# Three seams between the stages of a two-layer transformer kernel are overlapped, under a new memory map

**Profile.** The page is one execution under the profiler, slowest core; times in us unless marked ns, Lnnn a source line. Parts: engine busy times, 40 slices in busy tenths (PEclk is TensorE's granted clock), DMA queues, the critical chain, the costliest instruction groups (busy, mean ns, idle before and its releaser), DMA issues.

```text
span 2430.1 us, 36038 instructions
## 1 busy us (share of the span) xinstructions
PE 2283.9 (94%) x13942; PEld 1891.2 (78%) x13942; DVE 1025.7 (42%) x2547; ACT 726.9 (30%) x1564; POOL 730.5 (30%) x634
## 2 busy tenths in 40 slices
PE   6999997889999699999999999969999997999999
PEld 5888886778888578888888888857778785888887
DVE  2323324245665533233242222168777774232221
ACT  1112110044554312121111111137666663111111
POOL 6500002334344382000730000026666665700000
PEclk9999997599999889999999999979999998999999
DMA  5200004600000031000310000020000001300000
GB/s 160 58 0 0 0 1 142 226 1 1 1 0 1 14 106 34 0 0 0 91 40 1 0 0 0 1 74 2 2 3 2 2 2 39 102 18 15 2 18 18
DMA packets 40362, 71.43 MB, mean 29 GB/s; under 512 B 5776, under 2 KB 7568, under 8 KB 40240
## 3 DMA queue, kind: packets, MB, share of 16 engines
q1 hardware_dynamic: 29216, 49.70, 6.9%
q10 hardware_dynamic: 11024, 20.06, 2.3%
HBM read 57.09 MB, written 12.65 MB: 29 GB/s over the span
## 4 chain that ended last, share of the span: by engine, by line
PE 84%; DVE 6%; issue 4%; ACT 2%; POOL 2%; DMA 1%; SPq 0%; DVEq 0%; POOLq 0%; ACTq 0%
PE ps L204 40%; PE ps L215 19%; PE ps L536 6%; PE ps L1061 3%; PE ps L1099 3%; PE ps L1084 2%; PE ps L1115 2%; PE ps L1453 2%; PE ps L1070 2%; PE ps L191 1%; PE ps L1132 1%; POOL sb_a_p L511 1%; DVE sb_a_p L1290 1%; PE ps L1450 1%; DVE sb_a_sums L831 1%
## 5 line engine op out<-in xcount | busy, mean ns | idle before, releaser
L204 PE MATMUL ps<-sb_ffn_xT_hi,sb_ffn_gate_hi 128*128 128x512 f32 (+1 forms) x704 | 277.2, 394 | 7.1 <-DVE sb_ffn_xT_lo L306 7.1
L204 PE MATMUL ps<-sb_ffn_xT_lo,sb_ffn_gate_hi 128*128 128x512 f32 (+1 forms) x704 | 276.4, 393 | 0.0
L204 PE MATMUL ps<-sb_ffn_xT_hi,sb_ffn_gate_lo 128*128 128x512 f32 (+1 forms) x704 | 276.4, 393 | 0.0
L215 PE MATMUL ps<-sb_ffn_down_hi,sb_ffn_hT_hi 128*128 128x512 f32 (+1 forms) x704 | 276.2, 392 | 0.0
L204 PE MATMUL ps<-sb_ffn_xT_lo,sb_ffn_up_hi 128*128 128x512 f32 (+1 forms) x704 | 274.3, 390 | 0.0
L204 PE MATMUL ps<-sb_ffn_xT_hi,sb_ffn_up_hi 128*128 128x512 f32 (+1 forms) x704 | 274.2, 390 | 0.0
L204 PE MATMUL ps<-sb_ffn_xT_hi,sb_ffn_up_lo 128*128 128x512 f32 (+1 forms) x704 | 274.2, 389 | 0.0
L215 PE MATMUL ps<-sb_ffn_down_hi,sb_ffn_hT_lo 128*128 128x512 f32 (+1 forms) x704 | 274.1, 389 | 0.0
L215 PE MATMUL ps<-sb_ffn_down_lo,sb_ffn_hT_hi 128*128 128x512 f32 (+1 forms) x704 | 274.1, 389 | 0.0
L264 ACT ACTIVATE sb_ffn_hT_hi<-sb_ffn_act 128x512 fp32r<-128x512 f32 (+1 forms) x176 | 111.2, 632 | 516.7 <-DVE sb_ffn_act L317 516.7
L317 DVE SCALAR_TENSOR_TENSOR sb_ffn_act<-ps,sb_ffn_act 128x512 f32<-128x512 f32 (+1 forms) x88 | 60.8, 691 | 446.7 <-PE ps L204 446.7
(11 more groups left out here) (174 smaller groups left out, 4598.9 us busy)
## 6 DMA issues: line engine op xcount, KB each, us to landing
sb_ffn_stage<-in_L_gate SPq DMA_DIRECT2D x20, 256.0 KB, 2.7
sb_ffn_stage<-in_L_up SPq DMA_DIRECT2D x20, 256.0 KB, 2.7
sb_ffn_stage<-in_L_down SPq DMA_DIRECT2D x20, 256.0 KB, 2.6
sb_ffn_stage<-merged_gate SPq DMA_DIRECT2D x20, 256.0 KB, 2.7
sb_ffn_stage<-merged_up SPq DMA_DIRECT2D x20, 256.0 KB, 2.6
sb_ffn_stage<-merged_down SPq DMA_DIRECT2D x20, 256.0 KB, 2.6
sb_a_p<-in_a_w SPq DMA_DIRECT2D x18, 256.0 KB, 5.7
out<-sb_x SPq DMA_DIRECT2D x4, 1024.0 KB, 4.3
```

Source lines behind the costliest of these rows:

```text
L204: last = pe.matmul(ps[0:width(m), 2 * (m % 2) + i, :], w[a][:, c:c + width(m)], M.xT[b][:, k, :], start=(k == 0 and q == 0), stop=(k == KD ...
L215: last = pe.matmul(ps[:, 4 + t, :], M.hT[a][0:width(m), m % HR, t * P:(t + 1) * P], M.down[b][0:width(m), m, :], start=(m == 0 and q == 0) ...
```

**Starting point.**

| what | us |
|---|---|
| median of 3 runs | 2431.59 (2431.41 to 2432.36) |
| the profiled execution, its time | 2431.89 |
| the profiled execution, its span | 2430.1 |
| PE busy in the span | 2283.9 (94%) |
| DVE, ACT, POOL busy | 1025.7, 726.9, 730.5 |
| share of PE in the chain that ended last | 84% |

**Reference program.**

```python
x = x + 0.5 * _L0_ffn_ref(_layernorm(x, axis=-1), ...)
x = x + _L0_attn_ref(_layernorm(x, axis=-1), ...)
x = x + 0.5 * _L0_ffn_ref(_layernorm(x, axis=-1), ...)
x = x + 0.5 * _L1_ffn_ref(_layernorm(x, axis=-1), ...)
x = x + _L1_attn_ref(_layernorm(x, axis=-1), ...)
x = x + 0.5 * _L1_ffn_ref(_layernorm(x, axis=-1), ...)
```

**Modification.** The first tiles of the next token stage (statistics, transposes, and the gate and up products of m = 0 and 1) move into the last steps of each attention. GpSimd goes from its last attention step straight to the splits of the token stage, each waiting for the reader of the memory it overwrites (`released`). In the last group of f01 GpSimd splits all 16 weight tiles of the second attention into gate and up memory that is done with, VectorE takes the statistics of 12 of 16 tiles, and the first sequence's tokens are normalised and transposed. The attentions' tensors are laid over gate, up, down, xT and hT of the token stage.

```diff
+def attn0_released(engine, s, kind, m):
+
+    if kind == "down" and m == 0:
+        engine.wait_ge(s.tp_done, BLK * C_UNITS * NSEQ)
+    elif kind == "down" and m < 4:
+        engine.wait_ge(s.pv_done, C_UNITS * NSEQ)
+    elif kind != "down" and m < 7:
+        engine.wait_ge(s.v_done, 2 * BLK * NSEQ)
+    else:
+        engine.wait_ge(s.out_done, QT * NSEQ)
...
@@ attn0_tensor, step
+        if isinstance(i, int) and (i, c) == (NSEQ - 1, 2):
+            pe.wait_ge(s.s_read, C_UNITS * NSEQ)
+            transposes(0)
+        if isinstance(i, int) and (i, c) == (NSEQ - 1, 3):
+            pe.wait_ge(s.pT_a, C_UNITS * NSEQ)
+            pe.wait_ge(s.pT_d, C_UNITS * NSEQ)
+            transposes(1)
+        if isinstance(i, int) and i == NSEQ and c < 2:
+            gate_up(c)
...
@@ attn0_vector, step
+        if isinstance(i, int) and (i, c) == (NSEQ, 2):
+            hidden()
...
+        if isinstance(i, int) and i == NSEQ - 1:
+            if c == 0:
+                statistics()
+            if c == 1:
+                normalised(0)
+            if c == 2:
+                token_rests_of(0)
+                normalised(1)
+            if c == 3:
+                token_rests_of(1)
...
@@ attn1_load
+    sp.wait_ge(f.w_split, passes * NM * 3)
+    for u, (n, k, m) in enumerate(W1):
+        if u >= 2:
+            sp.wait_ge(s.w_split, u - 1)
+        sp.dma_start(M.stage[u % 2], A[f"a1_{n}"][k * P:(k + 1) * P, :]).then_inc(s.w_in[u % 2], 16)
...
@@ attn1_pool
+    for u, (n, k, m) in enumerate(W1):
+        pool.wait_ge(f.up_done, NM * (NG * passes - 1) + m + 1)
+        pool.wait_ge(s.w_in[u % 2], 16 * (u // 2 + 1))
+        hi, lo = (part[:, :] for part in M.w[n][k])
+        pool.tensor_scalar(hi, M.stage[u % 2], 1.0, 0.0, ALU.mult, ALU.add).then_inc(s.w_hi, 1)
+        pool.wait_ge(s.w_hi, u + 1)
+        pool.tensor_tensor(lo, M.stage[u % 2], f32(hi), ALU.subtract).then_inc(s.w_split, 1)
+        if m == KD + 1 and n == "wo":
+            attn_rstd(pool, s, M, C, 0, EARLY, 1)
+    pool.wait_ge(f.acc_done, NG * GT * passes)
     pool.memset(M.vx[:], 0.0).then_inc(s.zeros, 1)
+    attn_rstd(pool, s, M, C, EARLY, NT, 2)
...
@@ attn1_tensor, step
+        if isinstance(i, int) and (i, u) == (NSEQ - 1, 5):
+            pe.wait_ge(s.mx, UNITS * NSEQ)
+            transposes(0)
+        if isinstance(i, int) and (i, u) == (NSEQ - 1, 6):
+            transposes(1)
+        if isinstance(i, int) and i == NSEQ and u < 2:
+            gate_up(u)
...
@@ attn1_vector: the statistics and the weight rests go
-    for t in range(NT):
-        last = dve.bn_stats(M.bn[:, t, :], X(0, t))
...
-    weight_rests(range(2 * KD))
...
+def attn1_first_tokens_vector(dve, s, M, X, ps, m, f, passes):
+
+    if m in (3, 4, 5):
+        attn_statistics(dve, s, M, X, range(4 * (m - 3), 4 * (m - 2)))
+    if m == 6:
+        dve.wait_ge(s.bn, 3)
+        attn_aggregate(dve, s, M, range(EARLY))
+    if m == NM - 3:
+        dve.wait_ge(s.rstd, 1)
+        for t in range(QT):
+            dve.tensor_scalar(M.xn[:, t, :], X(0, t), M.mv[:, t, 0:1], M.rstd[:, t:t + 1],
+                              ALU.subtract, ALU.mult).then_inc(s.xn, 1)
+    if m == NM - 1:
+        for t in range(QT):
+            dve.wait_ge(s.xT_hi, t + 1)
...
+    if m == NM:
+        dve.wait_ge(f.acc_free, GT + GT * NG * passes)
+        attn_statistics(dve, s, M, X, range(EARLY, NT))
+        dve.wait_ge(s.bn, 4)
+        attn_aggregate(dve, s, M, range(EARLY, NT))
...
@@ ffn_pool, split
+            elif opened:
+                released(pool, opened, kind, m)
+            pool.wait_ge(s.stage_in[u % 2], 16 * (u // 2 + 1))
...
@@ ffn_tensor: group 0 of an opened stage begins at m = 2
+            if opened and isinstance(g, int) and g == first * NG:
+                pe.wait_ge(opened.res, NT)
...
+            group(n * NG, n, True, m0=2)
...
@@ program, sync: the attention's splits are all done, then the loads
+                if chain_ and n:
+                    sp.wait_ge(run[n - 1][1].w_split, W0_COLS // D if run[n - 1][0] == "a0" else len(W1))
```

More of the change, by code:

```diff
@@ L115, in ffn_memory, with ffn_scales @@
     M.ad = mem.put(f"{tag}_ad", [P, D])
-    return M
-def ffn_load(sp, s, M, A, first, layers):
[L121 to L126, removed]
+    at = lambda n: mem.where[f"{tag}_{n}"]
+    M.zone = {n: (at(f"{n}_hi"), at(f"{n}_lo")) for n in ("gate", "up")}
+    M.down_at, M.down_end, M.xT_at, M.xT_end, M.hT_at = at("down_hi"), at("xT_hi"), at("xT_hi"), at("hT_hi"), at("hT_hi")
+    M.xn_at, M.stage_at, M.ad_at = at("xn"), at("stage"), at("ad")
+    return M
+def ffn_scales(sp, s, M, A):
+    full = NM - 1
+    for dst, n in ((M.ag, "ag"), (M.au, "au")):
+        sp.dma_start(dst[:, 0:full], A[n]).then_inc(s.scale_in, 16)
+        sp.dma_start(dst[0:width(full), full:NM], A[f"{n}_tail"]).then_inc(s.scale_in, 16)
+    sp.dma_start(M.ad[:, :], A["ad"].partition_broadcast(P)).then_inc(s.scale_in, 16)
+def ffn_load(sp, s, M, A, first, layers):
     u = first * NM * 3
@@ L168, in ffn_pool @@
     for n in range(first, first + len(layers)):
-        if n == first:
+        if n == first and not opened:
             rstd(n * NG)
@@ L180, in ffn_pool, with ffn_transposes, ffn_gate_up, ffn_tensor @@
             rstd(n * NG + g)
[L183 to L206, removed]
+def ffn_transposes(pe, s, M, C, ps, g, half, bank):
+    pe.wait_ge(s.xn, GT * g + 2 * half + 2)
+    for t in range(2):
+        for k in range(KD):
+            last = pe.transpose(ps[:, bank + t, k * P:(k + 1) * P], M.xn[:, t, k * P:(k + 1) * P], C.ident[:, :])
+    last.then_inc(s.t_done, 1)
+def ffn_gate_up(pe, s, M, ps, g, n, m):
+    if m == 0:
+        pe.wait_ge(s.x_lo, 2 * g + 2)
+    if m >= 2:
+        pe.wait_ge(s.h, NM * g + m - 1)
+    pe.wait_ge(s.w_split, (n * NM + m) * 3 + 2)
+    for i, (w, done) in enumerate(((M.gate, s.gate_done), (M.up, s.up_done))):
+        for k in range(KD):
+            c = m * D + k * width(m)
+            for q, (a, b) in enumerate(PASSES):
+                last = pe.matmul(ps[0:width(m), 2 * (m % 2) + i, :], w[a][:, c:c + width(m)], M.xT[b][:, k, :],
+                                 start=(k == 0 and q == 0), stop=(k == KD - 1 and q == 2))
+        last.then_inc(done, 1)
+def ffn_tensor(pe, s, M, C, ps, first, layers, opened, tokens):
     def down(g, n, m):
@@ L221, in down, with group @@
                 last.then_inc(s.down_done, 1)
-    def group(g, n, more):
-        for m in range(NM):
-            gate_up(g, n, m)
+    def group(g, n, more, m0=0):
+        for m in range(m0, NM):
+            ffn_gate_up(pe, s, M, ps, g, n, m)
             if m >= LAG:
@@ L229, in group @@
             pe.wait_ge(s.h, NM * g + NM - 1)
-            transposes(g + 1, 0)
+            ffn_transposes(pe, s, M, C, ps, g + 1, 0, 2)
+        elif tokens:
+            pe.wait_ge(s.h, NM * g + NM - 1)
+            tokens()
         down(g, n, NM - 2)
@@ L233, in group, with ffn_token_parts, ffn_scalar @@
             pe.wait_ge(s.h, NM * g + NM)
-            transposes(g + 1, 1)
+            ffn_transposes(pe, s, M, C, ps, g + 1, 1, 0)
         down(g, n, NM - 1)
-    transposes(first * NG, 0)
-    transposes(first * NG, 1)
+    if not opened:
+        ffn_transposes(pe, s, M, C, ps, first * NG, 0, 0)
+        ffn_transposes(pe, s, M, C, ps, first * NG, 1, 2)
     for n in range(first, first + len(layers)):
[L240 to L253, removed]
+        more = n + 1 < first + len(layers)
+        if opened and n == first:
+            group(n * NG, n, True, m0=2)
+            with pe.Fori(1, NG - 1) as i:
+                group(n * NG + i, n, True)
+        else:
+            with pe.Fori(0, NG - 1) as i:
+                group(n * NG + i, n, True)
+        group(n * NG + NG - 1, n, more)
+def ffn_token_parts(act, s, M, ps, g, half, bank):
+    act.wait_ge(s.t_done, 2 * g + half + 1)
+    act.activation(M.xT[0][:, :, 2 * half * P:2 * (half + 1) * P].rearrange("p k (t c) -> p t k c", t=2),
+                   ps[:, bank:bank + 2, :].rearrange("p t (k c) -> p t k c", k=KD), ACT.Copy).then_inc(s.x_hi, 1)
+def ffn_scalar(act, s, M, ps, first, layers, opened, tokens):
     def group(g, w, more):
@@ L265, in group @@
         if more:
[L266 to L270, removed]
+            ffn_token_parts(act, s, M, ps, g + 1, 0, 2)
+            ffn_token_parts(act, s, M, ps, g + 1, 1, 0)
+        elif tokens:
+            tokens()
+    if not opened:
+        act.wait_ge(s.scale_in, 80)
+        ffn_token_parts(act, s, M, ps, first * NG, 0, 0)
+        ffn_token_parts(act, s, M, ps, first * NG, 1, 2)
     for n, w in enumerate(layers, first):
@@ L274, in ffn_scalar @@
         group(n * NG + NG - 1, w, n + 1 < first + len(layers))
[L277 to L320, removed]
@@ new lines, in ffn_statistics, with ffn_aggregate, ffn_normalise @@
+def ffn_statistics(dve, s, M, X, xg):
+    for t in range(GT):
+        last = dve.bn_stats(M.bn[:, t, :], X(xg, t))
+    last.then_inc(s.bn, 1)
+def ffn_aggregate(dve, s, M):
```

(213 more changed lines are left out.)

243 lines of the change are left out of this document (138 added, 105 removed).

**Outcome.** Run time went down by 2.7%.

The changed kernel takes 2366.44 us (median of 4 runs, 2365.70 to 2367.66) where the kernel before takes 2431.76 (4 runs, 2431.41 to 2432.36): a ratio of 0.9732, 95% interval 0.9715 to 0.9749, or 65.3 us less. The profiled execution has a span of 2363.8 us, before 2430.1.

A forecast was written before the change was run, and what follows sets the result against it. TensorE was taken as busy inside the stages, but idle or at half clock at three seams, waiting for each next stage's serial start. Gains of 28, 23 and 14 us sum to 65: 2431.6 to 2367 us, range 2353 to 2385.

The forecast's parts named there:

- The middle seam: Token stage into the second attention: the first query and key product starts at 1593.9, not 1615.57; gain 28 us.
- The first, 23.4 us for the earlier first queries: Middle seam: VectorE keeps a quarter of the statistics, so its queries come at about 1598 instead of 1621.4.
- the second, 5 us for VectorE's low parts of the weights: Middle seam: the weight rests between the first score masks (2.4 us and 2.61) leave the chain.
- The seam behind the first attention: First attention into the token stage: 48 gate and up products, before ending at 871, come earlier; gain 23 us with delays.
- Its start: Seam behind the first attention: pair one can start at about 831.5, pair two at 838; last projections with residuals to 847.
- delays from added VectorE work: Seam behind the first attention: allowance for VectorE's added work, included in the 23 us gain.
- The last seam: Second attention into the last token stage: pair two ends at 2047, projections at 2054; gain 14 us with delays.
- The share of the moved products: Seams behind the attentions: in-order queues put the early pairs, 5.5 us each at the first, ahead of the last projections.
- The strongest way to slower: Clock, 0.50 in 850 to 860, stays at half through one token group: 90 us more, 2457 us; slower 0.015.
- The sum: Whole kernel: gains of 28, 23 and 14 us at the three seams make 65 us, 2431.6 to 2367.

The follow-up runs named there:

- everything put back: The changed kernel with all three seams put back and the scales reloaded, new memory map kept: 2426.91 us (11 runs), 0.9985 of the kernel before.

**Why the prediction was right, and which of its steps were not.**

- **The main cause.** The serial start of three stages is gone: a stage no longer begins with statistics, weight splits and transposes behind the last residual of its predecessor. With all three seams put back (that work again behind the residual, the new memory map kept) the kernel took 2419.7 us instead of 2366.4: 53.3 of the 65.3 us are the seams. Put back one by one they cost 17.3, 25.1 and 12.6 us. The forecast (2367 us, range 2353 to 2385) had this mechanism.

- **The middle seam, token stage into the second attention, forecast 28 us: right in mechanism, some 3 too many.** Put back alone it cost 25.1 us (23.0 to 27.4 by its single executions; in the trace the second attention got 27.3 longer). The forecast had two terms. The first, 23.4 us for the earlier first queries, came: they follow the residual by 4.4 us instead of 27.5, which is 23.1. What failed is the second, 5 us for VectorE's low parts of the weights (the weight rests), which were to leave the chain. They left, but between the first queries and the third product of queries and keys PE had products of its own to do one after another: 3.1 us of queries and keys, 3.1 us of values. Before, these ran while VectorE was at the weight rests. The chain of the kernel before (start us, us, engine tile line; first queries and third product):

```profile
1621.39 0.75 DVE sb_a_q L1271
...
1633.56 4.56 PE ps L1061 x24
```

The third product starts 25.0 us earlier relative to the residual (14.6 us behind it, before 39.6: 1633.56 less 1593.93), so only 1.9 of the 5 us came out. And 0.9 us went to the last token group, which now holds 0.87 us of transposes on PE.

- **The seam behind the first attention, forecast 23 us: the size is near, the account was wrong.** The forecast compared the ends of the same two products and put the difference down to weights and tokens. In the trace of the kernel before, 6.3 us of it are a reload of the scales, five small transfers and a halving. The new memory map made it needless: the changed kernel loads the scales only ahead of its first stage. From the middle of the first attention to the end of the token stage behind it, the kernel with the three seams put back took 844.2 us, with the reload also put back 850.2, the kernel before 850.4. The overlap itself was worth 12.8 us between one trace with and one without it, 18.9 together with the scales; three traces with it lie between 827.9 and 831.5, so the two together are worth 18.9 to 22.5 by the traces.

- **Its start was forecast too early.** The gate and up products of the first tile were to start at 831.5, and those of two tiles and the last projections to be over by 847. By the changed kernel's own clock that is 833.47 and 847.70, but this execution was 4.7 us ahead of that of the kernel before in the middle of that attention, so both came some 5 to 7 us late. The first tile waited for tokens, and not for weights as forecast: GpSimd had both splits done at 827.5, while the second transposes began at 828.97 and two groups of the attention's products, ahead of it in PE's order, ran to 833.47. The second of the two splits (start us, us, engine, line, operation, tiles, shapes):

```profile
826.25 1.28 POOL L190 TENSOR_TENSOR sb_ffn_up_lo<-sb_ffn_stage,sb_ffn_up_hi 128x512 fp32r<-128x512 f32 x1
```

The work moved ahead also put off GpSimd's last product in the attention: it came 85.5 to 85.6 us after the product in the middle in the four traces that have this work ahead, and 82.7 in the four that don't. These 2.9 us are the forecast's "delays from added VectorE work", for which it had taken off about one.

- **The last seam, forecast 14 us: right.** Put back alone it cost 12.6 us; f1 got 15.0 longer and the second attention 1.0 shorter, 14.0 by the traces. The path was near the forecast's as well: from GpSimd's last product the fifth weight tile was to be split after 11.7 us, two tiles of products done after 17 and the projections after 24; measured were 13.1, 18.9 and 25.6.

- **The share of the moved products.** The forecast counted the products of both tiles (11 us each time) as done early and the projections as later for it. With only these products put back behind the projections the kernel took 7.4 us more, 2373.8; most of the two seams is weights and tokens, and the products fill gaps and keep PE's clock up.

- **The strongest way to slower did not come.** PE's granted clock did not stay at half through a token group: it was 1.00 from 850 to 880 us, where before it was 0.50 to 860.

- **The sum was right partly by chance.** 65 us were forecast and 65.3 measured, but the parts that the change explains come to about 60: 53.3 for the seams and 6 to 7 for the reload (6.0 in its stretch, 7.2 by the medians). Some 3.4 us against the kernel before (interval of the ratio 0.9974 to 0.9995) remain with the new map, the seams and the reload put back. The forecast had no term for them. The traces show 4.1 us between the kernel before and the changed one in the opening of the first attention, whose code and waits the seams don't touch. There the traces of the kernel before, the changed one and its six variants fall into two kinds, and both kinds hold kernels with the new map; the stretch of the kernel before, then of the changed one (window, us, busy and instructions of PE, PEld, DVE, ACT, POOL, clock, DMA share, GB/s):

```profile
470.00:515.00 45.00, 35.95 (x253) 32.81 (x252) 14.06 (x18) 14.18 (x27) 7.74 (x5) 0.85 0.00 1
```
```profile
470.00:515.00 45.00, 36.42 (x280) 32.84 (x279) 14.55 (x19) 15.37 (x29) 10.89 (x7) 0.94 0.00 1
```

Four traces (the kernel before, and the changed one with the first seam, the middle seam, or all three and the reload put back) have a mean clock of 0.84 or 0.85 here and take 345.5 to 346.1 us to the middle of the attention; the other four have 0.94 or 0.95 and take 341.4 to 342.0. The difference of 0.09 over 45 us is 4 us of full clock, about as much as the times differ. The seams and the reload lie behind this point. In the second attention, too, the clock differs: it took 430.7 to 435.8 us among four kernels that open it alike, and from 1900 to 1950 us the kernel before had a mean clock of 0.93 where the one with everything put back had 1.00, an estimated 3.5 us. The single executions say the same: the kernel before took 2422.5 to 2434.8 us in 15 of them, at mean clocks from 0.969 to 0.963, and the kernel with everything put back 2422.9 to 2428.6 in 11, at 0.968 to 0.966. So the 3.4 us are most likely dips of the clock that came more often in the one than in the other. Whether the new placement of the tensors makes them rarer, or chance does, stays open.

**What to carry to other kernels.**

Read a seam from the wait that ends last, and then ask what ends next: with VectorE out of the way PE's own products, one behind the other, set the pace, and only two of five us came out. When end points of a chain are compared, name each piece between them, for a small reload of constants can hide there: 6 us here. And work put into the gaps of a tail can be worth more than the gaps, where it keeps the clock of PE from falling: with the first gate and up products put back behind the last projections, the first seam cost 5.2 us in one pair of traces, where the gaps account for 2.7.

**What the runs showed of the hardware that was not expected.**

GpSimd's 16 splits ran inside the last token group ahead of the second attention, and one of VectorE's operations slowed down beside them, at no cost to the kernel. VectorE's work in that group by line (line engine op tiles shapes xcount, busy us, mean ns, idle before), kernel before:

```profile
L320 DVE TENSOR_TENSOR sb_ffn_hT_lo<-sb_ffn_act,sb_ffn_hT_hi 128x512 fp32r<-128x512 f32 (+1 forms) x11 | 7.6, 692 | 7.7 <-ACT sb_ffn_hT_hi L264 7.7
L317 DVE SCALAR_TENSOR_TENSOR sb_ffn_act<-ps,sb_ffn_act 128x512 f32<-128x512 f32 (+1 forms) x11 | 7.6, 691 | 59.1 <-PE ps L204 59.1
```

and changed kernel:

```profile
L364 DVE TENSOR_TENSOR sb_ffn_hT_lo<-sb_ffn_act,sb_ffn_hT_hi 128x512 fp32r<-128x512 f32 (+1 forms) x11 | 10.4, 942 | 7.7 <-ACT sb_ffn_hT_hi L302 7.7
L361 DVE SCALAR_TENSOR_TENSOR sb_ffn_act<-ps,sb_ffn_act 128x512 f32<-128x512 f32 (+1 forms) x11 | 7.6, 691 | 47.4 <-PE ps L227 47.4
```

The operation with both inputs in SBUF went from 692 to 942 ns, the one with an input in PSUM stayed at 691. With the work ahead of the second attention taken out of this group again, in the changed kernel, the first was back:

```profile
L370 DVE TENSOR_TENSOR sb_ffn_hT_lo<-sb_ffn_act,sb_ffn_hT_hi 128x512 fp32r<-128x512 f32 (+1 forms) x11 | 7.6, 692 | 7.7 <-ACT sb_ffn_hT_hi L307 7.7
```

The Trainium skill, "SBUF — State Buffer", section "Who interferes with whom", says that a VectorE instruction with two SBUF inputs contends with a GpSimd instruction that reads SBUF, and one with at most one such input, outside its two-port modes, does not; this trace agrees with both halves, 942 against 692 ns and 691 against 691. PE was busy all through (25.00 of 25 us from 1525 to 1550), so the 2.8 us more of VectorE cost nothing there; the 0.9 us by which the group got longer are the 0.87 us of transposes that PE now does in it.

Also not expected: eight kernels that do the same work up to there differ by the granted clock in the opening of the first attention, a mean of 0.84 to 0.85 or 0.94 to 0.95 in the same 45 us, and with it by 4 us in the time. Executions of one kernel differ too: the kernel before took 2422.5 us at a mean clock of 0.969 and 2434.8 at 0.963.
